# Scores of the last layer per edge direction, with block-masked keys over all 128 rows; other fills at the start and other orders of work

### Which function is being tuned?

```python
self_feat = concat(v, where(row_sum(v) == 0, 0, q)) @ W_self.T + b_self
output = self_feat
for d in range(2):                                   # the two directions of an edge
    A = (adj_f if d == 0 else swapaxes(adj_f, 1, 2))[:, :, :NONGT, :]
    cond = A.sum(-1)
    vb = A @ w_bias + b_bias                          # one label for each edge
    kv = self_feat[:, :ng]
    qh = (self_feat @ Wq[d].T + bq[d]).reshape(B, N, H, dh)
    kh = (kv @ Wk[d].T + bk[d]).reshape(B, ng, H, dh)
    aff = einsum('bnhd,bmhd->bnhm', qh, kh) / sqrt(dh)
    aff = where(cond[:, :, None, :] > 0, aff, NEG) + vb[:, :, None, :]
    w = softmax(aff, axis=-1)
    out_t = einsum('bnhm,bmf->bnhf', w, kv)
    output = output + einsum('bnhf,hgf->bnhg', out_t, Wout[d]) + bout[d]
return v + relu(output)
```

### Which lines change?

The scores of a group are no longer made by strip but by direction. A direction's tile of keys is now 16 heads by 20 keys over all 128 rows, each row being zero outside its own head, and one matmul with all 128 rows gives all heads of that direction (320 columns) on top of one matmul with the labels. DVE makes the first direction's key tile straight from PSUM (bias and mask in one instruction), GpSimd the second's. Clipping is one DVE instruction for each direction, and its bounds are read by broadcast, so ACT's copy of them to every head is gone. In the first microseconds the transposes that only fill time are placed differently (16 ahead of the condition instead of 12 and 2, and 4 instead of 3 before the first projection), and the condition's two transposes both wait for the silu. All four orders and the dealing of banks are new; their strings are cut here to their first lines.

```diff
--- before.py
+++ after.py
@@ -138,7 +138,7 @@
     steps = [Step("sum3", 0, ["sum3"], ["sum3"]),
              Step("self3", 0, ["self3"], ["self3"]), Step("qk3", 0, ["q3_0", "q3_1", "k3"], ["q3_0", "q3_1", "k3"])]
     for k in range(5):
-        both = [("S3", 2 * k), ("S3", 2 * k + 1)] if k < 2 else [("T3", k - 2)] if k < 4 else ["a3"]
+        both = [("S3", k)] if k < 2 else [("T3", k - 2)] if k < 4 else ["a3"]
         steps.append(Step("u3", k, (["vb"] if k == 0 else []) + both, (["vb"] if k == 0 else []) + both))
     steps.append(Step("y3", 0, ["y3"], ["y3"]))
     return steps
@@ -167,35 +167,35 @@
 
 ORDERS = {
     "PE": (
-        "AAACBDBAeeBeADsBBCDADDDAeDCDAeDAAeDCDABDCADAsDABDBAeCABDDDDAADDADADDABCDDCADBDACDCDAsADBACsDAeBDABDA"
...
+        "AeDACBBABBABADDAeDeDDCBAsBDABDAADBsDACDAeCDDAADDDDAACCDAADDDADDADADCDACDBACBDeDAADsBBADeCDAsDBAADDAB"
...
 BANK_OF = (
-    "0234567104702615203476157216354206374065127347130723645072630746521365273041532670415276436140532615"
...
+    "0234567102364503645173206546214601572436074523405172630517246310257402347064257301623750725304127504"
...
@@ -406,8 +406,7 @@
         edge1 = sb("edge1", [B * NK3, 2, D])
         gcond = sb("gcond", [D, B])
         keep = sb("keep", [D, B, 2, NK3])
-        nbias = sb("nbias", [D, B, 2, NK3])
-        ceiling = sb("ceiling", [D, B, 2 * HS * NK3])
+        ceiling = sb("ceiling", [D, B, 2, NK3])
 
         VS = HS * (4 * DH2 + DH2)
 
@@ -433,8 +432,8 @@
             t.fk = space[:, 7, :].rearrange("p (s t) -> p s t", s=2)
             t.probs = space[:, 0:NP, :].rearrange("p s (i k) -> p s i k", i=HS)
             t.probsT = space[:, NP:2 * NP, :].rearrange("p s (i k) -> p s i k", i=HS)
-            t.p3 = space[:, 0:NP, :].rearrange("p s k -> p (s k)")[:, 0:S4 * 2 * KS].rearrange("p (u d i m) -> p u d i m", u=S4, d=2, i=HS)
-            t.p3T = space[0:KS, NP:NP + 2, :].rearrange("k p t -> k (p t)").rearrange("k (u d t) -> k u d t", u=S4, d=2)
+            t.p3 = space[:, 0:NP, :].rearrange("p s k -> p (s k)")[:, 0:S4 * 2 * KS].rearrange("p (d a m) -> p d a m", d=2, m=NK3)
+            t.p3T = space[0:KS, NP:NP + 2, :].rearrange("k p t -> k (p t)").rearrange("k (d u t) -> k d u t", u=S4, d=2)
             t.fyT = flat(t.fz[:, :, :])
             t.fnegmax = own("fnegmax", [D, UA, PAIR])
             t.frsum = own("frsum", [D, UA, PAIR])
@@ -479,7 +478,7 @@
             t.rT3 = t.q3[:, 0, :]
             t.k3 = own("k3", [D, 2, n * NK3])
             t.kv3 = own("kv3", [D, n, HS, NK3])
-            t.kbd = own("kbd", [D, n, 2, HS, NK3])
+            t.kbd = space[:, 6:8, :].rearrange("p s k -> p (s k)")[:, 0:2 * S4 * KS].rearrange("p (d a m) -> p d a m", d=2, m=NK3)
             t.vb3 = own("vb3", [KS, n, 2, D])
             t.nmax3 = own("nmax3", [D, 2, 4 * HS])
             t.rsum3 = own("rsum3", [D, 2, 4 * HS])
@@ -528,7 +527,6 @@
         adj_summed = sem("adj_summed")
         edge_link = sem("edge_link")
         bias_ready = sem("bias_ready")
-        ceiling_ready = sem("ceiling_ready")
         x_stored = sem("x_stored")
 
         var_ready = count("var_ready")
@@ -559,6 +557,7 @@
         x3_ready = count("x3_ready")
         kv_ready = count("kv_ready")
         kbd_ready = count("kbd_ready")
+        kbd1_ready = count("kbd1_ready")
         shifted3 = count("shifted3")
         exp3_ready = count("exp3_ready")
         rel_ready = count("rel_ready")
@@ -734,10 +733,9 @@
 
             def last(P, g):
                 def block_keys(b):
-                    for d in range(2):
-                        kk = w[g].k3[:, d, b * NK3:(b + 1) * NK3].unsqueeze(1).to_broadcast([D, HS, NK3])
-                        ins = pool.tensor_tensor(w[g].kbd[:, b, d, :, :], kk, wide(head4[:, :], NK3), ALU.mult)
-                    ins.then_inc(kbd_ready.of(g), 1)
+                    for d in range(1, 2):
+                        kk = w[g].k3[:, d, :].unsqueeze(1).to_broadcast([D, S4 * HS, NK3])
+                        pool.tensor_tensor(w[g].kbd[:, d, :, :], kk, wide(head16[:, :], NK3), ALU.mult).then_inc(kbd1_ready.of(g), 1)
 
                 for what, k, _, _ in STEPS[P.letter]:
                     if what == "qk3":
@@ -748,11 +746,11 @@
                         block_keys(0)
                     elif what == "u3" and k < 2:
                         pool.wait_ge(*max3_ready.nth(g, k))
-                        pu = w[g].p3[:, 2 * k:2 * k + 2, :, :, :].rearrange("p u d i m -> p (u d i) m")
+                        pu = w[g].p3[:, k, :, :]
                         pool.tensor_tensor(pu, pu, wide(w[g].nmax3[:, k, :], NK3), ALU.add).then_inc(shifted3.of(g), 1)
                     elif what == "u3" and k < 4:
                         pool.wait_ge(*rinv3_ready.nth(g, k - 2))
-                        pu = w[g].p3[:, 2 * k - 4:2 * k - 2, :, :, :].rearrange("p u d i m -> p (u d i) m")
+                        pu = w[g].p3[:, k - 2, :, :]
                         pool.tensor_tensor(pu, pu, wide(w[g].rinv3[:, k - 2, :], NK3), ALU.mult).then_inc(normed3.of(g), 1)
                     yield
 
@@ -789,10 +787,6 @@
                             act.wait_ge(adj_summed, p - 1)
                         loaded, labels, _ = edge_views(p)
                         act.activation(labels, loaded, ACT.Copy).then_inc(adjf_ready, 1)
-                    else:
-                        act.wait_ge(bias_ready, 1)
-                        by_head = nbias[:, :, :, :].rearrange("p b d m -> p (b d) m").unsqueeze(2).to_broadcast([D, B * 2, HS, NK3])
-                        act.activation(ceiling[:, :, :].rearrange("p b (d i m) -> p (b d) i m", d=2, i=HS), by_head, ACT.Copy).then_inc(ceiling_ready, 1)
                     yield
 
             def front(P, g):
@@ -892,11 +886,11 @@
                     if what == "u3":
                         if k < 2:
                             act.wait_ge(*shifted3.nth(g, k))
-                            pu = w[g].p3[:, 2 * k:2 * k + 2, :, :, :].rearrange("p u d i m -> p (u d i m)")
+                            pu = flat(w[g].p3[:, k, :, :])
                             act.activation(pu, pu, ACT.Exp).then_inc(exp3_ready.of(g), 1)
                         elif k < 4:
                             act.wait_ge(*P.full(("T3", k - 2)))
-                            act.activation(w[g].p3T[:, 2 * (k - 2):2 * (k - 2) + 2, :, :].rearrange("k u d t -> k (u d t)"), P.bank(("T3", k - 2))[0:KS, :],
+                            act.activation(flat(w[g].p3T[:, k - 2, :, :]), P.bank(("T3", k - 2))[0:KS, :],
                                            ACT.Copy).then_inc(P.free_sem(("T3", k - 2)), 1)
                     elif what == "y3":
                         act.wait_ge(*P.full("y3"))
@@ -973,7 +967,7 @@
                             pe.wait_ge(qkv_in, 16)
                         if g == 0 and c == 0:
                             banks_free(P, empty=["q_0"])
-                            fill(P.bank("q_0"), 3)
+                            fill(P.bank("q_0"), 4)
                             pe.wait_ge(*P.drained("ln0"))
                         of_chunks(P, f"q_{c}", 0, c, after=["ln0"] if c == 0 and g > 0 else [])
                         of_chunks(P, f"k_{c}", 1, c)
@@ -1132,36 +1126,29 @@
                             kv = w[g].kv3[:, 0, :, :].rearrange("p i m -> p (i m)")
                             pe.matmul(P.bank("vb")[0:KS, tok(0, 2)], kv, w3[:, 6:8, :].rearrange("p d g -> p (d g)"),
                                       start=True, stop=True).then_inc(P.full_sem("vb"), 1)
-                            pe.wait_ge(bias_ready, 1)
                         if k < 2:
-                            banks_free(P, empty=[("S3", u) for u in (2 * k, 2 * k + 1)])
-                            for u in (2 * k, 2 * k + 1):
-                                label = edge0[:, 1, :, P.base * NK3:(P.base + 1) * NK3].unsqueeze(2).to_broadcast([D, 2, HS, NK3])
-                                pe.matmul(P.bank(("S3", u))[:, 0:2 * KS].rearrange("p (d i m) -> p d i m", d=2, i=HS), ident[:, :], label,
-                                          start=True, stop=False)
                             if k == 0:
-                                pe.wait_ge(*kbd_ready.nth(g, 0))
-                                banks_free(P, drained=[f"q3_{d}" for d in range(2)])
-                            for d in range(2):
-                                for u in (2 * k, 2 * k + 1):
-                                    ins = pe.matmul(P.bank(("S3", u))[:, d * KS:(d + 1) * KS], w[g].q3[strip(u), d, tok(0)],
-                                                    w[g].kbd[strip(u), 0, d, :, :].rearrange("p i m -> p (i m)"), start=False, stop=(d == 1))
-                                    if d == 1:
-                                        ins.then_inc(P.full_sem(("S3", u)), 1)
+                                pe.wait_ge(bias_ready, 1)
+                            banks_free(P, empty=[("S3", k)])
+                            scores = P.bank(("S3", k))
```

(87 more changed lines are left out.)

### Where does the old version spend its time?

One profiled execution on the slowest core, in us unless ns is written; L12 is line 12 of the kernel. 1 busy time (PEld: TensorE's weight loads), 2 busy tenths in 40 slices (PEclk: granted clock), 3 DMA queues, 4 the chain that ended last, 5 costly groups with the idle time before them and its releaser, 6 DMA issues.

```text
span 161.9 us, 4389 instructions; the slowest of 8 cores (160.2 to 161.9 us)
## 1 busy us (share of the span) xinstructions
PE 152.9 (94%) x1454; PEld 131.8 (81%) x1454; DVE 127.5 (79%) x478; ACT 117.7 (73%) x439; POOL 65.4 (40%) x126
## 2 busy tenths in 40 slices
PE   6999999999999999999999999899799999999983
PEld 5689999897989988898897767678678879898761
DVE  0558848688999999888788888867799678888872
ACT  3603979998887797768259999965999977833562
POOL 1213233648627445553352242152142043447940
PEclk9999999999999999999999999999999999999997
DMA  3999999500000000000000000000000000000002
GB/s 71 207 248 305 242 293 203 194 2 4 0 0 6 0 4 4 0 0 4 0 0 6 0 0 2 4 0 0 4 0 0 4 2 0 2 4 0 0 4 65
DMA packets 6461, 7.63 MB, mean 47 GB/s; under 512 B 547, under 2 KB 5464, under 8 KB 6440
## 3 DMA queue, kind: packets, MB, share of 16 engines
q1 hardware_dynamic: 6096, 7.14, 16.6%
q10 hardware_dynamic: 344, 0.22, 0.5%
HBM read 7.09 MB, written 0.26 MB: 45 GB/s over the span
## 4 chain that ended last, share of the span: by engine, by line
PE 79%; ACT 7%; DVE 6%; issue 3%; DMA 2%; POOL 1%; SPq 0%; DVEq 0%; POOLq 0%
PE bank L942 10%; PE bank L956 7%; ACT space L856 6%; PE bank L994 6%; PE bank L1009 5%; PE bank L1003 5%; PE bank L926 5%; PE bank L986 5%; PE bank L1020 5%; PE bank L961 4%; PE bank L920 3%; PE bank L1085 3%; PE bank L1147 3%; PE bank L1140 3%; PE bank L1077 2%
## 5 line engine op out<-in xcount | busy, mean ns | idle before, releaser
L641 POOL TENSOR_TENSOR rstd<-veps,half 128x1 f32<-128x1 f32 x24 | 13.2, 551 | 37.8 <-DVE veps L1252 29.7
L689 POOL TENSOR_TENSOR space<-space,frinv 128x256 f32<-128x256 f32 x32 | 19.3, 612 | 21.0 <-DVE frinv L1292 20.8
L802 ACT ACTIVATE space<-bank,fnegmax 128x128 f32<-128x128 f32 x64 | 22.8, 378 | 2.1 <-DVE fnegmax L1287 2.0
L856 ACT ACTIVATE space<-bank,negmax 128x128 f32<-128x128 f32 x64 | 23.0, 419 | 0.6 <-DVE negmax L1395 0.6
L827 ACT ACTIVATE mhid<-bank,col 128x128 f32<-128x128 f32 x48 | 13.8, 367 | 7.7 <-PE bank L956 7.6
L942 PE MATMUL bank<-mhT,w_qkv 128*128 128x128 f32 x128 | 17.0, 284 | 0.3 <-issue 0.2
L942 PEld LDWEIGHTS bank<-mhT,w_qkv 128*128 128x128 f32 x128 | 15.9, 200 | 0.9 <-DVE mhT L1265 0.5
L856 ACT ACTIVATION_READ_ACCUMULATOR space<-bank,negmax 128x1 f32 x64 | 16.5, 260 | 0.0
L956 PE MATMUL bank<-mhT,w_up 128*128 128x128 f32 x96 | 14.0, 281 | 0.3 <-DVE mhT L1265 0.3
L802 ACT ACTIVATION_READ_ACCUMULATOR space<-bank,fnegmax 128x1 f32 x64 | 13.9, 217 | 0.0
L1287 DVE TENSOR_REDUCE fnegmax<-bank 128x2 f32<-128x256 f32 x32 | 11.9, 414 | 1.9 <-PE bank L994 1.7
(11 more groups left out here) (184 smaller groups left out, 404.4 us busy)
## 6 DMA issues: line engine op xcount, KB each, us to landing
w_mod<-in_w_mod SPq DMA_DIRECT2D x1, 896.0 KB, 17.1
w_qkv<-in_w_qkv SPq DMA_DIRECT2D x1, 768.0 KB, 8.6
w_up<-in_w_up SPq DMA_DIRECT2D x1, 768.0 KB, 9.1
w_down<-in_w_down SPq DMA_DIRECT2D x1, 768.0 KB, 10.9
w_out<-in_L_cond_W_out SPq DMA_DIRECT2D x1, 512.0 KB, 14.4
w_l<-in_w_l SPq DMA_DIRECT2D x2, 256.0 KB, 8.7
w_raw<-in_w SPq DMA_DIRECT2D x1, 512.0 KB, 7.0
adj<-in_mask_BxSxSx_ik SPq DMA_DIRECT2D x1, 440.0 KB
```

The costliest lines, as they stand in the source:

```text
L641: pool.tensor_tensor(w[g].rstd[:, stat, 0:n], w[g].veps[:, stat, 0:n], half[:, 0:n], ALU.pow).then_inc(rstd_ready.of(g), 1)
L689: pool.tensor_tensor(p, p, wide(w[g].frinv[:, u, :], D), ALU.mult).then_inc(fnormed.of(g), 1)
L802: ins = act.activation(w[g].fprobs[:, u % NP, b, :], P.bank(("S", u))[:, tok(b)], ACT.Exp, bias=w[g].fnegmax[:, u, b:b + 1], accum_out=w[g ...
L856: ins = act.activation(w[g].probs[:, u % NP, i, :], P.bank(("A", u))[:, tok(i)], ACT.Exp, bias=w[g].negmax[:, u, i:i + 1], accum_out=w[g]. ...
```

### How fast was the old version?

| | us |
|---|---|
| median of 3 runs | 163.67 (163.65 to 164.26) |
| the profiled execution | 163.63 |
| its span on the slowest core | 161.9 (the cores: 160.2 to 161.9) |
| TensorE busy | 152.9 (94%) in 1454 passes |
| VectorE busy | 127.5 (79%) in 478 instructions |
| ScalarE busy | 117.7 (73%) in 439 instructions |
| GpSimd busy | 65.4 (40%) in 126 instructions |

### What happened to the run time?

The kernel now needs 10.5% more time.

| | before | after |
|---|---|---|
| median, us | 163.75 (163.65 to 164.26) | 180.94 (180.84 to 181.15) |
| span of the slowest core, us | 161.9 | 179.3 |
| mean granted clock of TensorE, by core | 0.994 to 1.000 | 0.828 to 0.833 |
| TensorE busy, us | 152.9 in 1454 passes | 170.5 in 1393 passes |

The kernel is slower: the ratio is 1.105 (95% interval 1.102 to 1.108). TensorE makes 61 passes less and is busy 17.6 us longer, which is the whole loss (the span grew by 17.4 us). In 6 of its 50 executions in all the kernel before shows the same lowered clock on two cores or more and takes 181 to 183 us, and the ratios leave those out, while every execution of the changed kernel shows it on at least four cores.

What follows compares the result with a forecast made beforehand. TensorE, busy 94% of the span, was taken to bound the kernel; 163.67 us less 0.4 (start) and 0.5 (last layer) made 162.8 us, perhaps 0.2 us more gave 162.6 us, range 161.3 to 164.3 us (8 in 10).

Steps and rivals of the forecast that it cites:

- the new orders cost at worst a few waits: All four queues and banks: late evictions or keys bring recurring waits of 0.2 to 0.5 us, ending at 164.8 us; slower 0.19.
- The denser start: First projection's first eight passes: full pace sooner wins up to 1.0 us of their 1.88 us; 0.4 us counted.
- The last layer: Last layer's scores: eight 320-column passes a group make 2.15 us instead of 2.28 us, 0.5 us less for four groups.
- The sum: Whole kernel: 163.67 - 0.4 - 0.5 = 162.8 us, with perhaps 0.2 us more from fewer, longer instructions and the tail: 162.6 us.

### Why was the prediction wrong?

**What happened.** The forecast was 162.6 us, and it measured 180.9 us. The main cause is TensorE's clock. At about 12 us the granted clock falls from 1.00 (2.4 GHz) to 0.81 of that, on four to eight of the cores, and stays there to the last stage, so that nearly every pass of a kernel that is bound by TensorE is longer: 16 passes of the first projection take 2.13 us instead of 1.85 us, two 320-column passes 0.66 us instead of 0.54 us. TensorE's busy time grew by 17.6 us, the span by 17.4 us. What sets it off is the order of the very first steps: with six steps of TensorE's queue alone put back, so that the queries and keys of the first two groups no longer stand back to back at 7.5 us, the kernel took 164.2 us and the clock fell in none of ten executions. In the four kernels that had the new early order, with one break in it at most, it fell in all 19 executions.

**The step that failed: the new orders cost at worst a few waits.** The prediction took the new orders for a matter of waits of 0.2 to 0.5 us and put the worst case at 164.8 us. Its range ended at 164.3 us. No wait appears in the changed kernel that could explain the time: TensorE's longest, apart from that for the identity at the start, was 1.1 us for weights coming from memory, on one core. The new order took waits away instead: on core 4 TensorE made 44 passes without idle time between 7 and 12 us, where it makes 36 with 0.34 us idle when the six steps are put back. The reasoning priced each pass by what it took before and held the clock for a constant; the profile before read 1.00 up to its last microseconds.

**What the runs showed in its place.** The denser start alone and the new last layer alone keep the clock: they took 162.8 us and 163.6 us. Start and last layer as changed with the first 16 us in the old order kept it in three executions of four. The new early order with at most one break lost it every time, as changed (180.9 us, 4 executions), with the old start (181.6 us, 6), with the old later order (185.4 us, 4), and with one 0.6 us break at 11 us (181.0 us, 5). It kept it, 9 times in 10, where three breaks of some 0.5 to 0.65 us thinned out the work from 7 to 12 us (164.2 us). With as many passes and no idle time, but in the old order and with up to seven identity transposes instead of projections, the clock fell in 2 executions of 11; in the kernel before, on the same chip, in 3 of 25.

The work of the single core doesn't decide it. The slowest core of the changed kernel waited 1.1 us for its weights just before 11.7 us, with 32 passes from 7 to 12 us, and its clock fell at the same moment as its neighbour's, which had 44 passes. With the old start a core with 44 passes kept 1.00 to the end while another with 43 was at 0.81 from 16 us on.

The Trainium skill, page "TensorE: Matmul & The Clock Gate", Part 1, describes a peak-current limiter that takes a whole die to 13/16 of the clock (1.95 GHz) once three of its four cores run dense matmuls and holds it while the load lasts, and says that it depends on the data. The granted clock of 0.81 agrees with the level, and its hold to the last stage agrees. That a core waiting for its weights was lowered with the others is in keeping with a limit on more than one core; the part on data no run here shows by itself. That page of the Trainium skill has the whole die lowered; here neighbours went in pairs, with cores 4 and 5 at full clock (159.8 and 160.9 us) beside cores 6 and 7 of the same die at 0.83 (177.5 and 180.3 us), so for this kernel the measurement decides. No run here measured a current.

**The denser start: right in kind, too small.** The prediction said that the first projection would run at full pace sooner, and counted 0.4 us of at most 1.0 us. Alone it gave 1.0 us (163.82 to 162.78 us, ratio 0.993), and eight passes of the first projection took 1.16 us instead of 1.88 us on the slowest core. The term was mis-sized: in the kernel before, the three slowest cores still ran those passes at about half pace (1.88 to 2.07 us) and a faster core already took 1.16 us, so the time of the slowest core got the whole of what was at stake.

**The last layer: the passes right, the gain too large.** The prediction priced eight passes of 320 columns a group at 0.84 ns a column, 2.15 us. At full clock they took 0.54 us for two, 2.16 us for eight. Making the first direction's keys takes DVE 543 ns where its bias alone took 230 ns (313 ns more, forecast 250), and the eviction takes 485 ns (forecast 480). But alone the layer gave only 0.2 us (ratio 0.9986, 0.9974 to 0.9998), not 0.5 us: TensorE waits 1.1 us instead of 0.5 us ahead of the weighted sum over the keys, so the shorter passes at least in part became a wait there.

**The sum: right on the cores at full clock, partly by luck.** The cores that kept the clock in two executions of the changed kernel took 159.0 to 161.0 us, those before the change 160.2 to 161.9 us. So on such cores about 0.9 us was won, where the prediction had 1.1 us, but its terms were off in opposite ways: the start gave 1.0 us instead of 0.4 us, the last layer 0.2 us instead of 0.5 us. For the whole kernel the gain isn't shown: with the clock kept by the six steps or by three breaks it took 164.2 us, no less than before. The loss measured is 17.2 us.

**What stays open.** The kernel before shows the lower clock in 6 of 50 executions, so each case is a matter of how often, and the counts are small. The kernels of a set ran on one chip, but not every set on the same chip: the changed early order, without the three breaks or the six steps, lost the clock in each of the three sets in which it ran; the two cures (six steps put back, three breaks) were measured in a fourth set, on a chip on which the kernel before lost the clock in 3 executions of 25 (on the chips of the second and third set in 2 of 14 and 1 of 7), but the changed kernel itself wasn't run beside them. Whether it is the count of real matmuls, their being back to back, what they multiply, or the data movement beside them that matters most is not told apart either; nor is why a single break only delays the fall, or why some pairs of cores escape it.

### What carries over to other kernels?

A kernel whose profile reads a granted clock of 1.00 may still stand close to a state in which the chip lowers it: this one, with TensorE 94% busy on all eight cores, was in it in 6 of 50 executions before anything was changed. Read the span and the granted clock of every core first, before any row of instructions; where the clock fell, no row of waits or instructions names the cause. A new order of the first steps can cost more than everything else in a change gains: measure the parts of such a change apart, and try a looser order just ahead of the point where the clock fell.

### What did the runs show of the hardware?

- The granted clock has a level between the two usual ones (1.2 and 2.4 GHz): 0.81 of 2.4 GHz. In the profiled executions it set in between 11 and 16 us and stayed until the last stage.
- With the new order in the first 16 us and the old one after it, TensorE idled 3.4 us between 30 and 60 us (busy 26.6 of 30 us). The granted clock then read 0.50 from 38 to 42 us and came back to 0.81, not to 1.00. With the two orders the other way round it read 0.50 from 38 to 44 us, behind a wait of 6.3 us, and came back to 1.00.
- The lower clock came to pairs of cores (0 and 1, 2 and 3, 4 and 5, 6 and 7) at different moments, and could leave out a pair of a die whose other pair had it. It came to a core whose TensorE was idle for 0.66 of the microsecond in which it fell, together with its busy neighbour.
- With the lower clock (0.833 in the mean) the span of a core whose TensorE is 94% busy grew by 11% (161.9 to 179.3 us), not by the 23% of 1 / 0.81: a run of 128-column passes went from 0.116 to 0.133 us a pass, 320-column passes from 0.27 to 0.33 us, and the other engines' busy times grew by only 2.2 us (DVE), 3.8 us (ACT) and 0.4 us (GpSimd), the change to the last layer included.
